# Attention over maxima rows: statistics of x ahead of the first exponential, the first rows copied from PSUM

## The diff under test

The measurements of x (`bn_stats`) and the statistics of its last sixteen blocks, which stood in the loop (`MEASURE`, `STATISTICS`), move into the prologue (`BETWEEN`), and the exponential of the first maxima moves behind all the statistics. The rows of the first step's upper half take another way: for each head four matmuls write three rows into a PSUM bank at partitions 96 to 98, and ScalarE (heads 0 and 2) or VectorE (heads 1 and 3) copies them straight to `q_op`; no DMA is used for them. The counts of later rows move by one (`row_turn`). The wait for the lower keys goes to the first unit that uses such keys (`AKEYS0`). The tables of orders are new.

```diff
-KEY_ORDER = (2, 0, 5, 6, 7, 4, 1, 3)
+KEY_ORDER = (0, 3, 6, 7, 4, 5, 1, 2)
+AKEYS0 = min(n for n, u in enumerate(AU) if u[1] < 4)
-PV_AT = ((8, 12, 17, 19, 21, 21, 30, 33, 36, 42, 42, 42), (7, 10, 17, 17, 24, 24, 30, 30, 34, 41, 41, 43))
+PV_AT = ((10, 15, 17, 19, 19, 22, 30, 33, 37, 42, 42, 42), (7, 10, 17, 17, 24, 24, 30, 30, 37, 40, 42, 43))
...
+def row_turn(half, t):
+    return 2 * t + (0 if half else 1)
-DIAG_DELAY = 5
+DIAG_DELAY = 6
...
-BETWEEN = {... ('statistics', 2): 37, ('measure', 2): 31, ('weight', 1): 26, ('max', 1): 28, ('read rows', 1): 32 ...}
+BETWEEN = {... ('measure', 2): 3, ('measure', 3): 6, ('measure', 4): 16, ('measure', 5): 29, ('measure', 6): 29,
+           ('statistics', 2): 30, ('statistics', 3): 37, ('weight', 1): 45, ('max', 1): 28, ('read rows', 1): 35 ...}
-MEASURE = {(0, 0, 16): 3, (0, 1, 8): 4, (0, 1, 20): 5, (0, 1, 32): 6}
-STATISTICS = (1, 0, 6)
+MEASURE = {}
+STATISTICS = None
...
+        def first_rows_bank(h):
+            return st_ps[:, h, :] if h < STBANKS else mix_ps[:, :]
...
         def load_rows(engine, half, t):
-            engine.wait_ge(S["rows_copied"], 2 * t + (1 if half else 2))
+            engine.wait_ge(S["rows_copied"], row_turn(half, t))
...
+                elif what == "READ" and of[0] == "rows" and (of[1], u, par) == (1, 0, 0):
+                    act.wait_ge(S["zeros_spread"], 16 * 2 * (OPS - 1))
+                    for h in range(0, G, 2):
+                        act.wait_ge(S["first_rows_full"], h + 1)
+                        act.activation(q_op[MROW:MROW + NP3, 0, h, PT:C], first_rows_bank(h)[MROW:MROW + NP3, :], ACT.Copy)\
+                            .then_inc(S["first_rows_act"], 1)
                 elif what == "READ" and of[0] == "rows":
                     rows_copy(of[1], 2 * u + par)
-                    if (of[1], u, par) == (1, 0, 0):
-                        act.wait_ge(S["zeros_spread"], 16 * 2 * (OPS - 1))
-                        load_rows(act, 1, 0)
...
+                if kind == "rows" and (n, t) == (1, 0):
+                    pe.wait_ge(S["low_ready"], 1)
+                    for h in range(G):
+                        for i in range(4):
+                            mm = pe.matmul(first_rows_bank(h)[MROW:MROW + NP3, P * i:P * (i + 1)], top_p[:, 1, i, :, h],
+                                           identb[:, :], start=True, stop=True)
+                        mm.then_inc(S["first_rows_full"], 1)
+                    return S["first_rows_dve"], G // 2
...
                 if t == 0 and n == 0:
                     pe.wait_ge(S["upper_loaded0"], 32)
+                if t == 0 and n == AKEYS0:
                     pe.wait_ge(S["lower_loaded0"], 32)
...
-                if n == 0 or AU[n - 1][0] != half:
-                    pe.wait_ge(S["rows_loaded"], 32 * t + (16 if half else 32))
+                if t == 0 and half:
+                    pe.wait_ge(S["first_rows_act"], heads[-1] // 2 + 1)
+                    pe.wait_ge(S["first_rows_dve"], (heads[-1] + 1) // 2)
+                elif n == 0 or AU[n - 1][0] != half:
+                    pe.wait_ge(S["rows_loaded"], 16 * row_turn(half, t))
...
+                elif what == "READ" and of[0] == "rows" and (of[1], u, par) == (1, 0, 0):
+                    dve.wait_ge(S["zeros_spread"], 16 * 2 * (OPS - 1))
+                    for h in range(1, G, 2):
+                        dve.wait_ge(S["first_rows_full"], h + 1)
+                        dve.tensor_copy(q_op[MROW:MROW + NP3, 0, h, PT:C], first_rows_bank(h)[MROW:MROW + NP3, :])\
+                            .then_inc(S["first_rows_dve"], 1)
```

More of the change, by code:

```diff
@@ L142 @@
 SBANKS, STBANKS = 3, 3
-PV_AT = ((8, 12, 17, 19, 21, 21, 30, 33, 36, 42, 42, 42), (7, 10, 17, 17, 24, 24, 30, 30, 34, 41, 41, 43))
-SU_AT = (1, 1, 2, 3, 4, 5, 6, 7, 7, 8, 10, 11, 12, 13, 13, 14, 15, 16, 18, 18, 19, 21, 22, 23, 25, 26, 26, 27, 29, 29, 30, 32, 32, 33, 34, 35, 35, 38, 38)
+PV_AT = ((10, 15, 17, 19, 19, 22, 30, 33, 37, 42, 42, 42), (7, 10, 17, 17, 24, 24, 30, 30, 37, 40, 42, 43))
+SU_AT = (1, 1, 2, 3, 4, 5, 6, 7, 8, 8, 10, 11, 11, 12, 14, 14, 15, 16, 17, 18, 19, 20, 22, 23, 25, 26, 26, 27, 27, 29, 30, 31, 32, 33, 34, 34, 35, 38, 38)
 assert all(at > units[-1] for ats in PV_AT for at, units in zip(ats, PV_UNITS))
@@ L206 @@
 MASK_AFTER = {min(n + MASK_DELAY, (HALF1 if n < HALF1 else NSU) - 1): k for k, n in enumerate(DIAG_DONE)}
-DIAG_DELAY = 5
+DIAG_DELAY = 6
 DIAG_AFTER = {min(n + DIAG_DELAY, (HALF1 if n < HALF1 else NSU) - 1): k for k, n in enumerate(DIAG_DONE)}
 LAST_FINISH = {35: ['divide', 'times'], 36: ['fill ot'], 37: ['read ot']}
-LEFT_FINISH = [('read ot', 1), ('store', 0), ('divide', 1), ('times', 1), ('store', 1), ('read y', 0), ('add', 0), ('fill y', 0), ('fill ot', 1), ('fill y', 1), ('read y', 1), ('add', 1)]
@@ L218 @@
[L218 to L221, removed]
+LEFT_FINISH = [('read ot', 1), ('divide', 1), ('store', 0), ('times', 1), ('store', 1), ('read y', 0), ('fill y', 0), ('add', 0), ('read y', 1), ('fill ot', 1), ('fill y', 1), ('add', 1)]
@@ new lines @@
+PREPARE = {'norm': 0, 'fill xt': 5, 'read xt': 4, 'scan': 13, 'fill q': 12, 'read q': 12, 'mid q': 15, 'low q': 18, 'fill k': 15, 'read k': 19, 'mid k': 23, 'low k': 23, 'split': 24, 'scale': 65, 'fill v': 41, 'read v': 40, 'fill suf': 54, 'read suf': 54}
+FFN = {'halve': 16, 'near': 29, 'far': 41, 'fill ffn': 59, 'read ffn': 58, 'tanh': 61, 'gate': 61}
+FINISH = {'divide': 28, 'times': 51, 'fill ot': 65, 'read ot': 65, 'fill y': 68, 'read y': 68, 'add': 68, 'store': 62}
+AT = ({'max 0': 3, 'fill out 0': 7, 'read out 0': 7, 'fill rows 0': 10, 'read rows 0': 10, 'v': 14, 'fill rows 1': 32, 'read rows 1': 32, 'fill out 1': 24, 'read out 1': 33, 'weight 0': 13, 'weight 1': 28, 'parts 0': 7, 'parts 1': 25, 'load 1': 5, 'load 0': 34}, {'max 0': 5, 'fill out 0': 5, 'read out 0': 5, 'fill rows 0': 8, 'read rows 0': 10, 'v': 15, 'fill rows 1': 32, 'read rows 1': 32, 'fill out 1': 32, 'read out 1': 30, 'weight 0': 5, 'weight 1': 38, 'parts 0': 3, 'parts 1': 25, 'load 1': 3, 'load 0': 10})
@@ L340, in events @@
                     yield "FINISH", PIECES - AHEAD, None, [stage]
-FIRST = [('SETUP', 'measure', 0), ('SETUP', 'statistics', 0), ('PREPARE', 'norm', 0), ('SETUP', 'measure', 1), ('PREPARE', 'read xt', 0), ('PREPARE', 'fill xt', 0), ('SETUP', 'statistics', 1), ('PREPARE', 'read a', 0), ('PREPARE', 'fill a', 0), ('PREPARE', 'read b', 0), ('PREPARE', 'fill b', 0), ('PREPARE', 'norm', 1), ('SETUP', 'v zero', 0)]
-BETWEEN = {('mid q', 1): 7, ('statistics', 2): 37, ('first', 0): 10, ('first', 1): 10, ('read q', 0): -1, ('fill v', 0): 39, ('read suf', 1): 53, ('counts', 0): 36, ('fill v', 1): 41, ('scan', 1): 49, ('fill rows', 1): 32, ('mask', 3): 33, ('diag', 1): 27, ('read q', 1): 7, ('others', 0): 27, ('load', 0): 14, ('read xt', 1): 1, ('low k', 0): 7, ('fill a', 1): 4, ('third q', 1): 18, ('mid k', 0): 3, ('read v', 0): 41, ('read a', 1): 4, ('spread', 0): 13, ('mid q', 0): -1, ('max', 1): 28, ('mask', 1): 27, ('scan', 0): 37, ('others', 1): 42, ('low q', 1): 25, ('read b', 1): 5, ('fill suf', 0): 47, ('v', 0): 45, ('weights', 0): 25, ('fill b', 1): 4, ('third k', 0): 11, ('fill q', 1): 7, ('second', 1): 23, ('fill k', 1): 11, ('scale', 0): 20, ('read v', 1): 41, ('load', 3): 39, ('low q', 0): 6, ('fill k', 0): 3, ('fill suf', 1): 54, ('parts', 1): 29, ('mask', 0): 12, ('scale', 1): 48, ('diag', 3): 38, ('load', 1): 22, ('measure', 2): 31, ('diag', 0): 26, ('mid k', 1): 9, ('weight', 1): 26, ('read suf', 0): 47, ('diag', 2): 37, ('third q', 0): 3, ('low k', 1): 25, ('fill xt', 1): 3, ('read rows', 1): 32, ('second', 0): 20, ('load', 2): 25, ('mask', 2): 29, ('third k', 1): 19, ('fill q', 0): -1, ('read k', 1): 11, ('read k', 0): -1}
@@ new lines @@
+FIRST = [('PREPARE', 'fill xt', 0), ('SETUP', 'measure', 0), ('SETUP', 'statistics', 0), ('PREPARE', 'read xt', 0), ('PREPARE', 'read a', 0), ('PREPARE', 'norm', 0), ('SETUP', 'measure', 1), ('SETUP', 'v zero', 0), ('PREPARE', 'fill a', 0), ('PREPARE', 'fill b', 0), ('PREPARE', 'read b', 0), ('SETUP', 'statistics', 1), ('PREPARE', 'norm', 1)]
```

(12 more changed lines are left out.)

## What the kernel has to compute

```python
# x: 4 x 1024 x 128; 16 heads of 8 lanes; Wqkv 8 x 24, shared by the heads
xn = (x - mean(x)) / sqrt(var(x) + 1e-5)
q, k, v = split(xn.reshape(4, 1024, 16, 8).transpose(0, 2, 1, 3) @ Wqkv + bqkv, 3)
att = q @ k.T / sqrt(8)
mask = tril(ones((1024, 1024)), k=-1)
att = softmax(att * mask)          # masked scores are 0, and still count in the sum
s = (att @ v).transpose(0, 2, 1, 3).reshape(4, 1024, 128) @ Wr + br
z = fp8(clip(xn / input_scale)) * input_scale @ (weight_fp8 * weight_scale).T + bias
out = x + s * silu(z)
```

## The kernel as it stood

| | before |
|---|---|
| time, median of 3 runs (lowest to highest) | 559.74 us (556.96 to 560.72) |
| the profiled execution: its time, its span | 557.06 us, 555.3 us |
| TensorE matmul busy | 516.0 us (93%) |
| VectorE busy | 448.8 us (81%) |
| ScalarE busy | 455.1 us (82%) |
| GpSimd busy | 322.3 us (58%) |
| chain of waits: TensorE, ScalarE, VectorE, issue | 79%, 7%, 7%, 5% |
| 0 to 20 us: TensorE busy, VectorE busy, granted clock | 17.01, 12.90, 1.00 |
| 20 to 40 us: the same | 16.71, 18.14, 0.82 |
| 40 to 60 us: the same | 15.17, 11.60, 0.67 |

### Profiler output for the unedited kernel

The page is one execution under the profiler, slowest core; times in us unless marked ns, Lnnn a source line. Parts: engine busy times, 40 slices in busy tenths (PEclk is TensorE's granted clock), DMA queues, the critical chain, the costliest instruction groups (busy, mean ns, idle before and its releaser), DMA issues.

```text
span 555.3 us, 12860 instructions
## 1 busy us (share of the span) xinstructions
PE 516.0 (93%) x4052; PEld 248.8 (45%) x4106; DVE 448.8 (81%) x849; ACT 455.1 (82%) x945; POOL 322.3 (58%) x689
## 2 busy tenths in 40 slices
PE   7976799989999999999999999999999999999984
PEld 3444435443454435543554435543554444443342
DVE  5894789979897989879897989889897889788524
ACT  3637798889988998888988998889988888898872
POOL 4532674456755595568657595568657555554641
PEclk9965999999999999999999999999999999999999
DMA  8679153110720153020711154011711013000000
GB/s 258 150 203 265 36 172 102 31 45 3 248 55 8 39 173 106 26 64 26 232 45 36 31 173 111 19 64 37 222 46 43 22 48 85 2 22 1 4 20 38
DMA packets 41823, 45.97 MB, mean 83 GB/s; under 512 B 2326, under 2 KB 39574, under 8 KB 41494
## 3 DMA queue, kind: packets, MB, share of 16 engines
q1 hardware_dynamic: 40109, 43.30, 26.5%
q10 hardware_dynamic: 1647, 1.85, 1.2%
HBM read 21.63 MB, written 20.97 MB: 77 GB/s over the span
## 4 chain that ended last, share of the span: by engine, by line
PE 79%; ACT 7%; DVE 7%; issue 5%; ACTq 2%; POOL 0%; another core or an unknown queue 0%; POOLq 0%; DVEq 0%
PE pv_ps L1011 24%; PE st_ps L986 21%; PE s_ps L944 20%; PE mix_ps L862 5%; DVE tops L1191 4%; ACT probs L798 3%; PE mix_ps L884 3%; PE mix_ps L915 2%; PE mix_ps L921 1%; ACTq L567 1%; PE s_ps L851 1%; DVE tops L1203 1%; PE s_ps L964 1%; ACT diag L765 1%; PE mix_ps L904 1%
## 5 line engine op out<-in xcount | busy, mean ns | idle before, releaser
L798 ACT ACTIVATE probs<-st_ps 128x512 f32<-128x512 f32 (+2 forms) x624 | 321.0, 572 | 46.3 <-PE st_ps L986 43.5
L1191 DVE TENSOR_REDUCE tops<-s_ps 128x1 f32<-128x512 f32 (+4 forms) x465 | 273.5, 632 | 56.6 <-PE s_ps L944 55.5
L986 PE MATMUL st_ps<-q_op,k_op 128*128 128x512 bf16 (+3 forms) x714 | 196.0, 326 | 10.8 <-ACT probs L798 5.6
L944 PE MATMUL s_ps<-k_op,q_op 96*128 96x128 bf16 (+3 forms) x1080 | 196.5, 274 | 10.3 <-DVE tops L1191 7.2
L1379 POOL TENSOR_SCALAR_AFFINE_SELECT probs<-probs 128x128 f32<-128x128 f32 (+2 forms) x368 | 124.7, 356 | 75.6 <-ACT probs L798 73.5
L1011 PE MATMUL pv_ps<-probs,v_op 128*32 128x512 f32 (+3 forms) x1536 | 152.3, 494 | 0.5 <-POOL probs L1379 0.4
L986 PEld LDWEIGHTS st_ps<-q_op,k_op 128*128 128x128 bf16 x768 | 66.5, 97 | 134.6 <-ACT probs L798 83.0
L944 PEld LDWEIGHTS s_ps<-k_op,q_op 96*128 96x128 bf16 x1080 | 91.2, 98 | 63.6 <-DVE tops L1191 29.8
L1338 POOL TENSOR_SCALAR_AFFINE_SELECT diag<-diag 128x1024 f32<-128x1024 f32 x64 | 69.8, 1090 | 11.7 <-ACT diag L774 9.6
L765 ACT ACTIVATE diag<-s_ps 128x512 f32<-128x512 f32 x120 | 73.3, 611 | 0.0
L1221 DVE TENSOR_REDUCE tops<-diag 128x8 f32<-128x1024 f32 x60 | 72.5, 1208 | 0.0
(11 more groups left out here) (132 smaller groups left out, 457.9 us busy)
## 6 DMA issues: line engine op xcount, KB each, us to landing
split_dram<-qk_p SPq DMA_DIRECT2D x36, 384.0 KB, 3.6
q_op<-split_dram SPq DMA_DIRECT2D x32, 288.0 KB
k_op<-split_dram SPq DMA_DIRECT2D x32, 288.0 KB
split_dram<-qk_p SPq DMA_DIRECT2D x12, 192.0 KB, 4.8
out<-y SPq DMA_DIRECT2D x8, 256.0 KB, 2.1
x_all<-x SPq DMA_DIRECT2D x3, 512.0 KB, 7.5
split_dram<-qk_p SPq DMA_DIRECT2D x12, 96.0 KB, 2.4
split_dram<-qk_p ACTq DMA_DIRECT2D x12, 96.0 KB, 4.9
```

Of the source, the lines that this page charges most:

```text
L798: act.activation(probs[:, buffer(n, t, RING, NAU), 0:w], st_ps[:, buffer(n, t, STBANKS, NAU), 0:w], ACT.Exp, scale=SCALE)\
L944: mm = pe.matmul(s_ps[:, buffer(n, t, SBANKS, NSU), c * w:(c + 1) * w], q_op[0:MROW, t % OPS, h, P * i:P * (i + 1)], k_op[0:MROW, t % OPS, ...
L986: mm = pe.matmul(st_ps[:, buffer(n, t, STBANKS, NAU), c * nq:(c + 1) * nq], k_op[:, t % OPS, h, P * kb:P * (kb + 1)], q_op[:, t % OPS, h, ...
L1191: dve.tensor_reduce(tops[:, half, i % 4, heads[0]:heads[-1] + 1, slot], s_ps[:, buffer(n, t, SBANKS, NSU), 0:len(heads) * nk * P].rearrang ...
```

## Timing with the edit

The kernel now needs 2.6% less time.

| | before | after |
|---|---|---|
| time, median (lowest to highest) | 559.5 us (556.96 to 560.72, 4 runs) | 544.72 us (544.51 to 544.85, 4 runs) |
| ratio after to before, 95% interval | | 0.9741 (0.9707 to 0.9775) |
| span of the profiled execution | 555.3 us | 543.1 us |
| TensorE matmul busy | 516.0 us | 511.1 us |
| 30 to 40 us: TensorE busy, granted clock | 7.24, 0.63 | 4.86, 0.67 |

The change saves 14.8 us, three times the forecast. The profiled execution of before was one of its fastest (557.06 us), so the two traces show 12.2 us of the 14.8. Over all comparisons, executions of before with a mean granted clock of 0.981 took 556.8 to 558.6 us and those with 0.972 to 0.978 took 558.6 to 561.5 us; as there is no trace of a longer one, what the other 2.6 us are made of stays open.

A forecast was written before the change was run, and what follows sets the result against it. TensorE, busy 93% of the span, was taken to bound the kernel. The terms 3.5 - 1.5 + 2 + 1 = 5 us took 559.7 to about 554.5 us, range 546 to 564 us.

The forecast's parts named there:

- The failing step: Loop and tail: the new orders shift every stage, the page gives no term for them; 1 us of gain allowed.
- The first rows: Prologue: sixteen small matmuls and four copies, 2 to 3 us, replace the DMA wait; matmul starts near 43.5 to 44.5 us.
- The prologue as a whole: Prologue: DMA wait and two overlapping table loads go, about 3.5 us gained; sixteen more bn_stats cost about 1.5 us.
- The 1.5 us charged for sixteen measurements on VectorE: Prologue: sixteen more bn_stats where VectorE limits the maxima, some falling into its early idle; about 1.5 us lost.
- The stop in the loop: Loop near 122.6 us: last statistics switch tables twice and TensorE idles 1.87 us; the stop disappears, 2 us gained.
- The strongest case for the other side: Loop: new orders make TensorE wait 0.8 us in each of sixteen steps, about 567 us; slower by over 1% 0.14.

## Review

### Why the prediction was wrong

The forecast was 5 us; 14.8 us came. The side was right, the sizes were not.

- **The failing step: "the new orders shift every stage; the page gives no term for them", and 1 us for them.** This is the main cause of the outcome. With the new orders of the loop alone (nine tables: the order of keys and units, and the places of all stages), no data path changed, the kernel before went from 559.8 to 550.2 us, 9.6 us; put back to the old ones in the changed kernel, they cost 8.9 us. All the rest of the change, with the old orders, took it to 553.6 us, 6.1 us, where the forecast had 4. The traces show 7.2 of the 9.6 us: 3.2 by the end of step 0, and 0.86 in each of the four pairs of steps of the steady loop (steps 4 to 11); 2.4 are seen in no trace, as the profiled execution of before was faster than its median. Rows for that term were in the trace of before: 2.67 us of TensorE's idle in step 0 behind VectorE, which stood 3.12 us at a running sum, and a wait of TensorE for an exponential in each pair of steps (read as 0.65 us, in a complete record 0.37). The forecast looked at the prologue and at the stop, and passed over these. An estimate from them (2.67 and four times 0.37) is some 4 us: nearer, but not the 9.6.
- **The gain belongs to the tables together.** The order of keys and units alone gave 561.2 us, the places of the stages alone 561.9 us, both slower than before (558.6 and 558.9 us in their comparisons). In the steady loop the first half took away the wait for the exponential and made one for maxima (0.17 us more per pair), the second left that wait and put maxima and the running sum on the path (1.16 us more per pair). In the traces of both, TensorE's clock also fell at the stop in step 2, which took 2.6 us longer than before; how much either half would lose without that fall was not measured. So none of the waits named is "the" cause by itself: what was shown is that the gain needs both halves. How each number contributes was not tried.
- **The first rows: 2 to 3 us for matmuls and copies in place of the DMA, so that the first matmul starts near 44 us.** The wait for the DMA did go, but the matmul started at 46.46 us, since TensorE had its first scores and the values to do until 46.24; and 3.59 us of idle now stand in front of the matmuls that transpose the rows. With the DMA put back and everything else as after, the kernel took 544.7 us, the same. The 3.37 us of idle before the matmul were put down to the DMA, but with the new order of the prologue the same DMA causes no idle. Of the table loads, one stays right in front of the first exponential (46.04 us, before 45.75), which the forecast left out.
- **The prologue as a whole: 3.5 us less 1.5.** From the kernel with the loop's orders alone (550.2 us) to the changed kernel with the statistics still in the loop (549.2 us) all changes of the prologue together, its table loads among them, are worth 1.0 us. By the traces they bring the end of step 1 1.9 us forward, and about 1.2 of these are lost again at the stop, where this time TensorE's clock fell. The 1.5 us charged for sixteen measurements on VectorE were 0.1.
- **The stop in the loop, for the two table loads of the last statistics: 2 us.** The mechanism was right, and with the old orders so was the size: step 2 took 32.2 us before, and 30.0 with the statistics moved and the old orders kept. With the new orders the stop costs more. With the statistics put back into the changed kernel, it took 549.2 us, 4.5 more: TensorE idled 1.74 us in front of one matmul and 0.68 us for the exponentials behind the second table load, and its granted clock was 0.50 for over 3 us.

The sum as measured, taken in this order: 9.6 (orders of the loop) + 1.0 (prologue, the copies among it with 0.0) + 4.5 (statistics out of the loop) = 15.1 us against before at 559.8 us. The strongest case for the other side, new orders that add waits of 0.8 us in each step, did not happen for all nine tables; each half of them did add waits, of 0.1 to 0.6 us per step. Its time does not follow from its words either: 0.8 us in sixteen steps are 12.8 us, which gives 567 us only if all 5 us of gains are kept, not lost.

### What to carry to other kernels

An order table is a term of its own: before a size is put on it, list the waits of the busiest engine in one steady period and multiply by the number of periods. Take that for a lower bound: in a pair of steps 0.37 us of waiting was seen and 0.86 us were won. Four such pairs were worth more than the DMA that the change is named for. A wait that the profile puts down to a transfer is worth only what the engine would have done otherwise: see what stands before the waiting instruction in its own order. Before a wait is sized, see whether the record is complete: a matmul that is missing in front of a wait adds its length to it. And tables tuned together are judged together: undoing or taking over half of them measures the misfit, not the half.

### What the runs showed of the hardware

- A stop of TensorE can cost more than its idle time. With gaps of 1.74 and 0.68 us in step 2, one kernel kept a granted clock of 1.00 and lost 2.95 us; another with the same two gaps fell to 0.50 (1.2 of 2.4 GHz) from about 120.4 to past 123.5 us and lost 4.1 us. Why the clock fell in one and not in the other was not settled.
- VectorE's running sum of 128x512 (one tile in SBUF as both inputs) took 1.27 us with nothing of GpSimd beside it (after, 47.38 us). It took the same 1.27 us with GpSimd's selects on `probs` beside it for 1.21 us (before, 190.28 us), but 1.69 us in the steady loop of after, beside a select on `diag` and one on `probs` (244.26 us), and 1.95 us beside two subtractions, of which one took 2.07 us instead of 1.16 (before, 65 to 68 us). The Trainium skill, GPSIMD Engine Reference, section 1 "Specifications", says that the two engines share their SBUF interfaces and collide where a VectorE instruction has two SBUF inputs. The trace agrees with that in part: the 1.69 and 1.95 us fit it, the 1.27 us beside a select does not.
- Six table loads of 1.28 us became two, with all square roots ahead of the exponentials and eight tanh among them. The Trainium skill, ScalarE: Activation LUTs, section "Table sets: the hidden batching unit", says to batch by set and puts exponential and tanh into one set. The trace agrees: no load stands between them.
